# A four-layer decoder on eight cores: the first layer's weights as four tensors in device memory instead of one

### What does this kernel compute?

```python
q = h @ Wq.T + bq                       # h is 128 x 256, four matrices of 256 x 256, float32
k = h @ Wk.T + bk
v = h @ Wv.T + bv
phi_q, phi_k = elu(q) + 1.0, elu(k) + 1.0
kv_sum = cumsum(phi_k * v, axis=0)
x = x + (phi_q * kv_sum * SCALE) @ Wo.T + bo
```

### Which lines change?

In device memory the four matrices were one tensor of 128 rows of 8 KB, and a strip was read as 128 pieces of 2 KB that lie 8 KB apart. Now each matrix is a tensor of its own, 128 rows of 2 KB one behind the other. The tile in the core's memory, the number of transfers and their order are the same.

```diff
@@ sync_program
             load(l0b[:, :], IN["l0b"], "l0b")
             load(rows2, IN["row"], "row")
             for n in range(4):
-                load(w0[:, 512 * n:512 * n + 512], IN["w0"][:, 512 * n:512 * n + 512], "w0", n)
+                load(w0[:, 512 * n:512 * n + 512], IN[f"w0{n}"], "w0", n)
             load(identb[:, :], IN["c_identb"].bitcast(BF), "identb")
@@ _shared
     a = _constants()
-    a["w0"] = cat([_chunks(v["L0_attn_W" + n].T) for n in "qkvo"], 1)
+    for n, name in enumerate("qkvo"):
+        a[f"w0{n}"] = _chunks(v["L0_attn_W" + name].T)
```

### What does the profiler show before the change?

How to read it: one execution, slowest core, us unless ns; L and a number is a source line. 1 busy time by engine, 2 the same in 40 slices (tenths; PEclk the granted TensorE clock), 3 DMA queues, 4 the chain that set the end, 5 groups by cost and what they waited for, 6 DMA issues and landing times.

```text
span 301.1 us, 4238 instructions; the slowest of 8 cores (293.1 to 301.1 us)
## 1 busy us (share of the span) xinstructions
PE 259.8 (86%) x1746; PEld 194.6 (65%) x1747; DVE 175.8 (58%) x344; ACT 70.0 (23%) x160; POOL 68.1 (23%) x80
## 2 busy tenths in 40 slices
PE   5897788899899579989797989887999999789686
PEld 4784245467787348568466758665799986476265
DVE  1144989975719998629556935273245543557722
ACT  2014234252312131213114110402132202130021
POOL 4001004751547420003800600001003503000600
PEclk9559779799999966998599599799899999959999
DMA  5999991005957710300000000005000000000000
GB/s 77 311 350 340 316 317 43 0 2 164 307 220 279 224 57 3 122 2 1 0 0 2 0 0 2 2 1 208 0 2 2 1 0 2 0 2 0 0 0 20
DMA packets 7675, 25.45 MB, mean 85 GB/s; under 512 B 1748, under 2 KB 5076, under 8 KB 6246
## 3 DMA queue, kind: packets, MB, share of 16 engines
q1 hardware_dynamic: 7656, 25.18, 25.7%
HBM read 25.05 MB, written 0.13 MB: 84 GB/s over the span
## 4 chain that ended last, share of the span: by engine, by line
PE 48%; DVE 27%; issue 12%; POOL 5%; ACT 3%; DMA 2%; SPq 1%; POOLq 0%; DVEq 0%; ACTq 0%
PE bank L293 46%; DVE mxw L1321 2%; DVE ng L1200 2%; DVE ng L1175 2%; DVE mxw L1323 2%; DMA w<-in_w 2%; DVE mxb L1298 2%; POOL E L1571 1%; DVE mxw L1319 1%; DVE mxw L1326 1%; POOL rstd L1579 1%; DVE h L1118 1%; DVE o L1210 1%; DVE mxl L1268 1%; POOL mxq L1586 1%
## 5 line engine op out<-in xcount | busy, mean ns | idle before, releaser
L293 PE MATMUL bank<-identb 128*128 128x512 bf16 x196 | 56.5, 429 | 1.8 <-DVE ng L1200 1.8
L1579 POOL TENSOR_TENSOR rstd<-ve,mhalf 128x1 f32<-128x1 f32 x12 | 6.6, 552 | 130.8 <-DVE ve L1116 130.8
L293 PEld LDWEIGHTS bank<-identb 128*128 128x128 bf16 x196 | 19.5, 107 | 23.6 <-issue 6.7
L1584 POOL TENSOR_TENSOR mxw<-mxw 128x512 f32<-128x512 f32 x13 | 18.7, 1436 | 63.3 <-DVE mxw L1326 51.0
L293 PE MATMUL bank<-hT,w 128*128 128x128 f32 x172 | 23.6, 300 | 4.8 <-DMA w<-in_w 3.0
L293 PEld LDWEIGHTS bank<-hT,w 128*128 128x128 f32 x172 | 22.2, 211 | 6.7 <-DMA w<-in_w 3.3
L293 PE MATMUL bank<-nm,pick 64*128 64x128 f32 (+1 forms) x96 | 16.7, 329 | 4.8 <-DVE nm L1149 4.8
L293 PEld LDWEIGHTS bank<-nm,pick 64*128 64x128 f32 x96 | 14.8, 233 | 8.1 <-DVE nm L1149 7.5
L896 ACT COPY hT<-bank 128x128 f32<-128x128 f32 x22 | 4.8, 269 | 61.4 <-PE bank L314 61.4
L1200 DVE TENSOR_REDUCE ng<-bank 128x4 f32<-128x512 f32 x16 | 9.9, 682 | 14.6 <-PE bank L293 14.6
L1210 DVE RECIPROCAL o<-bank 64x128 f32<-64x128 f32 x12 | 10.6, 922 | 11.8 <-PE bank L293 11.7
(11 more groups left out here) (255 smaller groups left out, 463.5 us busy)
## 6 DMA issues: line engine op xcount, KB each, us to landing
w2f<-in_w2f SPq DMA_DIRECT2D x1, 4104.0 KB, 19.7
w0f<-in_w0f SPq DMA_DIRECT2D x3, 1024.0 KB, 11.9
mxraw<-in_mx SPq DMA_DIRECT2D x3, 1024.0 KB, 22.0
w<-in_t SPq DMA_DIRECT2D x3, 768.0 KB, 4.6
w<-in_w SPq DMA_DIRECT2D x1, 2048.0 KB, 29.6
w0f<-in_w2f SPq DMA_DIRECT2D x1, 2048.0 KB, 8.8
mxraw<-in_ssm SPq DMA_DIRECT2D x1, 2048.0 KB, 10.2
w<-in_w SPq DMA_DIRECT2D x4, 256.0 KB, 6.5
```

The costliest lines, as they stand in the source:

```text
L293: return e.matmul(out, lhsT, rhs, start=start, stop=stop, skip_group_check=True)
L1579: e.tensor_tensor(rstd[:, :], ve[:, :], mhalf[:, :], ALU.pow).then_inc(*inc("rstd", L))
L1584: e.tensor_tensor(u, u, c, ALU.add).then_inc(*inc("mxp", *key))
```

### What were the times without the change?

| what | before |
|---|---|
| time, median of 3 runs | 303.3 us (302.18 to 317.92) |
| time of the profiled execution | 302.92 us |
| span of the slowest core (core 2) | 301.1 us |
| spans of cores 0 to 7 | 298.2, 293.2, 301.1, 297.9, 295.6, 299.5, 293.1, 299.3 us |
| TensorE matmul busy, core 2 | 259.8 us (86%) |
| VectorE busy, core 2 | 175.8 us (58%) |
| mean granted TensorE clock, core 2 | 0.892 |
| transfers, core 2 | 7675 packets, 25.45 MB |

### What happened to the run time?

The edit saved 1.1% of the run time.

The changed kernel takes 299.49 us, the kernel before 303.3 us (medians of 7 runs each); the ratio is 0.9886 with a 95% interval of 0.9854 to 0.9918. So it is about 1.1% faster, 3.5 us by the ratio and 3.8 us by the medians: beyond the noise, within 2%.

The account below looks back on a forecast made before the run. It took TensorE's wait for the first weight strip as the bound. It expected 0 to 1 us off the landing and 301.5 us, without an explicit sum, range 296 to 305; all cores punctual meant 301.1 - 6.8 + 1.8, about 296.

Parts of the forecast that it names:

- Where the kernel is bound: First 9 us: TensorE waits for the first weight strip, 6.07 us on the slowest core; no other transfer met up to 60 us.
- the wait is paid twice: Start of the slowest core against punctual core 6: 2.2 us at the start, 4.6 us in the 59 instructions behind it.
- packets, bytes and issue times stay: Loads of the weight strips: as many packets of the same size, no bytes or transfer removed, same issue times on the queue.
- the landing would come 0 to 1 us earlier: First strip's transfer: 0 to 1 us off the landing, too little to keep every core's clock up.
- the 2.2 us named for keeping the clock up: First strip: how much earlier it would have to land to keep every core's clock up, about 2.2 us.
- the forecast gain of 1.8 us: Whole run: predicted 301.5 us; within 2% had chance 0.74, faster by over 2% 0.2.
- The reason given: During TensorE's wait: packets slow, not few (64 GB/s, DMA engines busy 0.91); neighbouring addresses may shorten them somewhat.
- The rival: First strip: packets of a compact 256 KB tensor obstruct each other, landing 3 us later, 306 us; no separate chance given.
- all cores punctual would give about 296 us: Whole run, every core's strip punctual: span 301.1 - 6.8 = 294.3, plus 1.8 us by which run time exceeds span.

### Why was the prediction right in its sign and in where the wait lies, and its gain half too small?

The main cause of the measured 1.1% (303.3 to 299.49 us, ratio 0.9886, interval 0.9854 to 0.9918): the first weight strip, the 256 KB that TensorE waits for at the start, was read in pieces of 2 KB that lie exactly 8 KB apart, and in that layout one core of a pair of neighbours (0 and 1, 2 and 3, and so on) gets it 1.1 to 3.3 us later than the other (15 of 16 pairs in the traces of the four kernels that read it so; 0.7 us in the last, where both were late). That last pair holds core 2, the slowest: there it took 6.07 us, TensorE started at 8.6 us and not at 6.4, and the time is that of the slowest of eight cores. The compact layout evens the cores out: the strip takes 4.0 to 4.6 us on all eight, and the slowest span falls from 301.1 to 297.3 us. Five changes to the kernel before hold this up; "die span" is the span of the slowest core of a die in the mean over executions, 301.0 us before and 297.0 with the change. With four compact blocks inside the one tensor it was 297.0 us, as with the change; with four tensors of their own, but rows of 8 KB, 300.4, near that of before. With only the first strip compact it was 296.3 us; with only the other three compact the kernel took 303.73 us, ratio 1.0001. And with rows of 10 KB, so that the pieces lie further apart, the kernel took 298.36 us, ratio 0.9812 (0.9731 to 0.9893).

Point by point:

- **Where the kernel is bound, and that only the first strip is on the path: right.** The prediction said that TensorE waits for this one transfer, and that no other is met in the chain up to 60 us. The two kernels that gave the new layout to the first strip alone or to the other three alone show it: a die span of 296.3 us (297.0 with the full change) against a ratio of 1.0001.
- **That the wait is paid twice, once itself and once by the halved clock (0.50, 1.2 GHz) behind it: right.** With the old layout and extra matmuls in the wait, the clock from 8.6 to 12 us was 1.00 on core 0, where it had been 0.51, and two late cores were through their next 59 instructions at 20.7 and 20.8 us, where late cores had been at 23.4 and 25.1. On the slowest core the change gave 1.44 us by the landing and 1.50 us behind it. Idle time isn't all of the clock's story: in the same run it was 0.73 from 12 to 16 us, with TensorE busy throughout.
- **That packets, bytes and issue times stay: right.** 7675 packets and 25.45 MB before and after, with the same counts by size.
- **That the landing would come 0 to 1 us earlier, too little to keep every core's clock up: this is the step that failed, in size.** On the five late cores it came 1.3 to 2.5 us earlier (6.84 to 4.37 on core 7, 5.86 to 4.56 on core 5), and on the three early cores 0.8 us later. From the slowest core to the slowest core the chain shows 6.07 and 4.56 us. That was less than the 2.2 us named for keeping the clock up, and still half of the gain there, 1.50 us, came from the clock. So the forecast gain of 1.8 us was 3.5 to 3.8 us. The 1.8 us aren't the sum of the terms given either: a landing 0 to 1 us earlier with nothing back from the clock makes 302.3 to 303.3 us. The measured time lies in the forecast range because that was 9 us wide, not because this step was sized rightly. The numbers of before held the hint: a transfer of the same size took 3.3 us on core 1 and 5.9 us on its neighbour 0, and the neighbours' spans, 293.2 and 298.2, 299.5 and 295.6, 293.1 and 299.3, differ in the same way. I took the early core as a lucky one and priced the late cores as normal, when a layout can end their lateness.
- **The reason given, that the packets are slow and neighbouring addresses may shorten them: half right.** The packets were slow and became shorter: from 5 to 6.5 us, busy time divided by packets gives 0.24 us each before and 0.10 after (an estimate, over eight cores). But it isn't the neighbouring addresses: pieces 10 KB apart have no neighbours either, their packets take 0.10 us as well, and the first strip lands after 3.5 to 4.3 us. The distance matters, not the closeness.
- **The rival, that a compact region would put the cores in each other's way and cost 3 us: fell.** No core had the strip later than 4.6 us.
- **That all cores punctual would give about 296 us: not reached.** On five cores TensorE still waits 0.4 to 1.0 us, and the 59 instructions behind the wait take 13.3 us there, and 14.95 on core 5; only cores 1 and 6 show 11.7. The clock goes with it: from 8.6 to 20 us its mean is 0.59 on core 5, 0.70 on core 0 (13.3 us) and 0.85 on core 6 (11.7 us), and it was 0.50 on core 2 before (16.45 us). What sets how long the clock stays low is open: cores 1 and 6 had waited longer (1.2 and 1.4 us) than the five with 13.3 us. In the kernel with rows of 10 KB 11.7 us is seen on four cores, and 298.36 us is the nearest that any run came.

The Trainium skill ("DMA: Bandwidth & Descriptors", Latency and other measured facts) states that copies with a row pitch of a large power of two run slower, 207 GB/s at 512 KiB down to 103 at 4 MiB (214 with the 4 MiB padded by 4 KiB), and that padding the pitch or a compact layout restores the rate; it calls the aliasing of memory channels an inference. Here a like loss appears at 8 KB, for a strip of 256 KB and in the pairing of cores; that it is the same effect is not shown. The two cures both worked (299.49 and 298.36 us). Why 8 KB is bad is not shown by any run: that the pieces fall on a few channels which both cores of a pair then want is my reading, and pitches of 4 or 16 KB weren't tried. The compact strip's own pitch of 2 KB is a power of two and does no harm.

### What carries over to other kernels?

The first transfer that an engine waits for deserves its own look, on every core and not just the slowest: when the same transfer takes 3.3 us on one core and 5.9 on its neighbour, there is something to win, and another layout in device memory (compact, or rows padded from 8 to 10 KB as here) costs little to try. Price such a wait with what it does to TensorE's clock: here a start 1.44 us earlier on the slowest core was worth 2.9 us at the end of the next 59 instructions. And of several strips only the one that was waited for first was worth changing.

### What did the runs show of the hardware that I had not expected?

- Reads of 2 KB pieces that lie 8 KB apart (a pitch of 8 KB) are served unevenly within a pair of cores: 3.4 to 3.8 us for the one, 5.0 to 6.7 us for the other, in all four pairs of the run with rows of 8 KB, and the sides change from run to run. At a pitch of 10 KB, or compact, all cores lie between 3.5 and 5.1 us. The winner under 8 KB is a little faster than most cores with compact strips. With the first strip at 8 KB and the other three compact the winners lose that: 4.3 to 5.2 us, against 6.3 to 6.9 for their neighbours.
- The time of the same 59 TensorE instructions comes in steps about 1.6 us apart: in the traces of the seven kernels without added matmuls, 47 of the 53 values that the chains show lie at 11.7 to 12.1, 13.3 to 13.4 or 14.9 to 15.0 us, the other six between 15.7 and 16.6. The length of the wait ahead of them doesn't say alone which: with the change, after waits of 0.4 to 1.0 us they took 13.3 us on five cores, after 1.2 and 1.4 us 11.7 us on two, after 1.8 us 14.95 us on one.
- The granted clock can stay at its lower level under full load: on core 2 of the kernel before it is 0.50 in the mean from 8.6 to 20 us, in which TensorE is busy for 11.39 of 11.40 us.
